# A cross-attention and ternary feed-forward kernel: one VectorE copy becomes a transfer, two element-wise steps move to ScalarE, and all queues are reordered

**Profile.** How to read it: one execution, slowest core, us unless ns; L and a number is a source line. 1 busy time by engine, 2 the same in 40 slices (tenths; PEclk the granted TensorE clock), 3 DMA queues, 4 the chain that set the end, 5 groups by cost and what they waited for, 6 DMA issues and landing times.

```text
span 343.2 us, 6142 instructions
## 1 busy us (share of the span) xinstructions
PE 287.7 (84%) x2028; PEld 164.8 (48%) x2028; DVE 271.9 (79%) x520; ACT 244.8 (71%) x352; POOL 207.2 (60%) x383
## 2 busy tenths in 40 slices
PE   0355598687978988999899989998999999989994
PEld 0333255454435653575456535654566446534441
DVE  3698858899999998998999899989777556585541
ACT  1647779889899868686788678876883797577810
POOL 8060313655327891698469846985578737975880
PEclk9975569999999999999999999999999999999999
DMA  4797699993395229962994299429621401233546
GB/s 146 186 272 284 130 196 389 183 272 64 121 158 109 45 45 196 220 80 58 214 204 79 44 196 236 62 49 183 139 63 31 96 0 31 32 82 59 123 83 175
DMA packets 108398, 45.79 MB, mean 133 GB/s; under 512 B 99536, under 2 KB 99536, under 8 KB 107856
## 3 DMA queue, kind: packets, MB, share of 16 engines
q1 hardware_dynamic: 108368, 45.41, 61.1%
HBM read 17.05 MB, written 4.19 MB: 62 GB/s over the span
## 4 chain that ended last, share of the span: by engine, by line
PE 33%; POOL 28%; DVE 15%; issue 10%; ACT 6%; DMA 5%; SPq 3%; POOLq 0%; DVEq 0%; ACTq 0%
PE ps_f L1188 9%; POOL pT L583 7%; DVE neg_max L1575 5%; PE ps_q L1119 5%; PE ps_f L1207 4%; POOL h_int L544 3%; DMA k_stack<-k_src 2%; SPq L346 2%; ACT pT L832 2%; PE ps_f L1190 2%; PE ps_s L1081 2%; POOL x_mid L594 2%; PE ps_s L1078 2%; PE ps_s L1104 2%; POOL inv_h L527 2%
## 5 line engine op out<-in xcount | busy, mean ns | idle before, releaser
L583 POOL TENSOR_SCALAR_AFFINE_SELECT pT<-pT 128x256 f32<-128x256 f32 x128 | 55.9, 463 | 35.1 <-ACT pT L832 33.5
L1575 DVE TENSOR_REDUCE neg_max<-ps_s 128x6 f32<-128x768 f32 x64 | 60.7, 952 | 13.6 <-PE ps_s L1081 13.3
L832 ACT ACTIVATE pT<-ps_s,exp_scale 128x768 f32<-128x768 f32 x64 | 57.7, 901 | 17.8 <-PE ps_s L1105 16.5
L1188 PE MATMUL ps_f<-w_sign,yT 128*128 128x512 f16 x256 | 65.7, 379 | 3.1 <-ACT yT L792 1.6
L1119 PE MATMUL ps_q<-pT,v_aug 128*64 128x256 f32 (+1 forms) x512 | 56.0, 344 | 2.7 <-POOL pT L583 2.3
L814 ACT ACTIVATE h<-ps_f,dq_y 128x512 f32<-128x512 f32 x64 | 43.0, 686 | 14.1 <-PE ps_f L1190 12.5
L1207 PE MATMUL ps_f<-w_sign,hT 128*128 128x512 f16 x192 | 45.2, 379 | 0.0
L1119 PEld LDWEIGHTS ps_q<-pT,v_aug 128*64 128x64 f32 x512 | 31.8, 138 | 25.4 <-issue 9.4
L1665 DVE TENSOR_REDUCE amax_h<-h 128x1 f32<-128x1024 f32 x32 | 38.4, 1210 | 3.0 <-ACT h L814 2.8
L841 ACT ACTIVATE oT<-ps_q 128x256 f32<-128x256 f32 x64 | 24.3, 381 | 22.8 <-PE ps_q L1119 22.7
L1076 PE MATMUL ps_s<-k_stack,q_stack 96*128 96x128 f16 x128 | 29.8, 232 | 11.1 <-DVE neg_max L1575 6.9
(11 more groups left out here) (136 smaller groups left out, 567.8 us busy)
## 6 DMA issues: line engine op xcount, KB each, us to landing
v_in<-in_ctx SPq DMA_DIRECT2D x8, 512.0 KB, 5.2
x_in<-in_x SPq DMA_DIRECT2D x8, 512.0 KB, 4.7
out_y<-y_out SPq DMA_DIRECT2D x16, 256.0 KB, 2.3
h<-in_w1T SPq DMA_DIRECT2D x2, 1024.0 KB, 7.6
h<-in_w2T SPq DMA_DIRECT2D x2, 1024.0 KB, 8.5
h_int<-in_w1T SPq DMA_DIRECT2D x1, 1024.0 KB, 7.7
hT<-in_w1T SPq DMA_DIRECT2D x1, 1024.0 KB, 5.3
h_int<-in_w2T SPq DMA_DIRECT2D x1, 1024.0 KB, 13.3
```

What stands on the lines that cost most here:

```text
L583: last = pool.affine_select(out=diag, in_=diag, pattern=[[0, 2], [1, P]], compare_op=ALU.is_ge, fill=0.0, base=0, channel_multiplier=-1)
L832: act.activation(pT[p % 4][:], ps_s[0][:, :, 0:CAUSAL], ACT.Exp, scale=exp_scale[n % 2][:]).then_inc(exp_done, 1)
L1188: pe.matmul(ps_f[k % 2][:, :], yT[:, c, t, :], w1_sign[:, c, cols], start=c == 0, stop=False)
L1575: dve.tensor_reduce(neg_max[:, :, 2 * p:2 * p + 2].rearrange("p s h -> p h s"), bank[:, :, 0:CAUSAL].rearrange("p h (s k) -> p h s k", k=P ...
```

**Starting point.**

| | before |
|---|---|
| median of 3 runs | 347.16 us (345.16 to 347.32) |
| profiled execution, its own time | 344.97 us |
| its span in the profile | 343.2 us |
| busy TensorE (matmul) | 287.7 us, 84% |
| busy VectorE | 271.9 us, 79% |
| busy ScalarE | 244.8 us, 71% |
| busy GpSimd | 207.2 us, 60% |
| 16 DMA engines, hardware queue | 61.1% |

**Computes.**

```python
# x, ctx: (8, 256, 512) float32; 16 heads of 32; inner width 2048
x = x + tanh(g_xattn) * mha(layernorm(x), ctx, ctx)     # causal softmax attention, k = v = ctx
x = x + tanh(g_ffn) * ffn(layernorm(x))

def bit_linear(x, w, b):
    x_norm = x / sqrt(mean(x * x) + 1e-6) * dim ** -0.5
    scale = 127 / clip(max(abs(x_norm)), 1e-5)           # one scale for each row
    x_q = clip(round(x_norm * scale), -128, 127) / scale
    return x_q @ (sign(w) * mean(abs(w))).T + b

ffn(h) = bit_linear(gelu(bit_linear(h, w1, b1)), w2, b2)
```

**Patch.** For batches 2 to 7, `spread_max` on VectorE only copies the turned maxima from PSUM to `maxT`, and SyncE's queue sends one transfer that spreads them over the 16 heads of `q_stack`. ScalarE takes over `copy_v` from GpSimd, and the subtraction of the mean (`centre`) from VectorE, which now only negates the means and finds the largest value. The written orders of all queues change: the first loads, the first three batches, the loop body and the end.

```diff
# SyncE
+            def spread_max(n):
+                sp.wait_ge(max_copied, n - BY_DMA + 1)          # BY_DMA = 2
+                sp.dma_start(q_stack[n % 2][PARTS * HD:P, :, :],
+                             maxT[PARTS * HD:P, None, :].to_broadcast((2 * H, H, S))
+                             ).then_inc(max_spread, 16)
...
             load_x(0)
+            load_x(1)
+            load_weights(0)
+            load_v(1)
             load_gates()
-            load_x(1)
-            load_v(1)
+            load_x(2)
             turn_qk(0, 0)
             turn_qk(0, 1)
-            load_weights(0)
-            load_rows()
-            load_x(2)
             load_weights(1)
-            load_v(2)
             load_weights(2)
-            turn_qk(1, 0)
-            turn_qk(1, 1)
             load_weights(3)
             load_weights(4)
+            turn_qk(1, 0)
+            load_v(2)
+            turn_qk(1, 1)
...
                 turn_qk(n + 1, 0)
+                spread_max(n)
                 if n + 2 < B:
+                    load_v(n + 2)
                     load_x(n + 2)
-                    load_v(n + 2)
+                store(f - 1, 0)
                 turn_qk(n + 1, 1)
-                store(f - 1, 0)
-                store(f - 1, 1)
                 move_h(f, 0)
                 move_h(f, 1)
+                store(f - 1, 1)
# GpSimd, the loop and the end
-            def copy_v(n):
...
-                copy_v(n)
...
             mask_probs(7, 7)
-            add_b2(6)
-            add_residual(7, 0)
             add_residual(7, 1)
-            rms_gain(5, 1)
             add_residual(7, 2)
+            round_h(5, 1)
             add_residual(7, 3)
-            rms_limit(5, 1)
             gain_of_y(7)
+            add_b2(6)
# ScalarE
+            def centre(n):
+                act.wait_ge(mean_y_ready, n + 1)
+                if n:
+                    act.wait_ge(y_int_ready, NT * n)
+                for t in range(NT):
+                    act.activation(xc[:, t, :], x_mid[n % 3][:, t, :], ACT.Identity,
+                                   bias=neg_mean[:, t:t + 1]).then_inc(xc_ready, 1)
+            def copy_v(n):
+                act.wait_ge(v_loaded[n % 2], 16 * (n // 2 + 1))
+                if n == 0:
+                    act.wait_ge(consts_made, 6)
+                    act.wait_ge(tanh_done, 1)
+                else:
+                    act.wait_ge(pv_ready, PAIRS * n)
+                act.activation(v_aug[:, :, :, 0:HD], v_in[n % 2][:], ACT.Copy,
+                               scale=tanhs[:, 0:1]).then_inc(v_ready, 1)
...
                 turn_y(f, 0)
                 copy_dq(f)
+                copy_v(n)
                 gelu(f, 0)
...
                 exp(n, 0)
+                centre(n - 1)
                 exp(n, 1)
# TensorE: scores(n, 0), then shifted(n, 0)
-                    pe.wait_ge(max_ready, 2 * n - 1)
+                    if n <= BY_DMA:
+                        pe.wait_ge(max_ready, 2 * n - 1)
+                    else:
+                        pe.wait_ge(max_copied, n - BY_DMA)
...
-                    pe.wait_ge(max_ready, 2 * n + 1)
+                    if n >= BY_DMA:
+                        pe.wait_ge(max_spread, 16 * (n - BY_DMA + 1))
+                    else:
+                        pe.wait_ge(max_ready, 2 * n + 1)
# VectorE
             def spread_max(n):
                 dve.wait_ge(max_turned, n + 1)
+                if n >= BY_DMA:
+                    if n > BY_DMA:
+                        dve.wait_ge(max_spread, 16 * (n - BY_DMA))
+                    dve.tensor_copy(maxT[PARTS * HD:P, :], maxT_ps).then_inc(max_copied, 1)
+                    return
...
             def y_centre(n):
-                for t in range(NT):
-                    order.mark(dve.tensor_scalar(xc[:, t, :], x_mid[n % 3][:, t, :], mv_y[:, t, 0:1],
-                                                 None, ALU.subtract))
-                order.wait()
+                dve.wait_ge(xc_ready, NT * (n + 1))
                 order.mark(dve.tensor_reduce(amax_y[:], xc[:], AX.X, ALU.max, apply_absolute_value=True))
...
                 row_max(n, 7)
                 split_max(n)
-                scale_exp(n + 1)
-                y_stats(n - 1)
-                y_centre(n - 1)
                 spread_max(n)
+                y_stats(n - 1)
+                largest_h(f, 0, 0)
                 row_max(n + 1, 0)
-                largest_h(f, 0, 0)
+                largest_h(f, 0, 1)
```

More of the change, by code:

```diff
@@ L54 @@
 KEYS_AT = 2
+BY_DMA = 2
 WB = 4
@@ L255, in build @@
         max_ready = sem("max_ready")
+        max_copied = sem("max_copied")
+        max_spread = sem("max_spread")
         shifted_ready = sem("shifted_ready")
@@ L264, in build @@
         stats_y = sem("stats_y")
+        mean_y_ready = sem("mean_y_ready")
+        xc_ready = sem("xc_ready")
         gain_y_ready = sem("gain_y_ready")
@@ L685, in _ @@
                 add_residual(n, 3)
-            add_b2(5)
[L688 to L692, removed]
+                rms_back(f, 1)
+            gain_of_y(6)
+            rms_gain(5, 0)
+            rms_limit(5, 0)
+            mask_probs(7, 0)
+            add_b2(5)
             mask_probs(7, 1)
             mask_probs(7, 2)
+            round_h(5, 0)
             mask_probs(7, 3)
             mask_probs(7, 4)
+            rms_back(5, 0)
+            add_residual(7, 0)
+            split_dq(6)
+            rms_gain(5, 1)
             mask_probs(7, 5)
-            split_dq(6)
-            round_h(5, 0)
+            rms_limit(5, 1)
             mask_probs(7, 6)
-            rms_back(5, 0)
             mask_probs(7, 7)
-            add_b2(6)
-            add_residual(7, 0)
-            add_residual(7, 1)
-            rms_gain(5, 1)
-            add_residual(7, 2)
-            add_residual(7, 3)
-            rms_limit(5, 1)
-            gain_of_y(7)
+            add_residual(7, 1)
+            add_residual(7, 2)
+            round_h(5, 1)
+            add_residual(7, 3)
+            gain_of_y(7)
+            add_b2(6)
             rms_back(5, 1)
-            round_h(5, 1)
             split_dq(7)
@@ L845, in _ @@
             keep_k(0, 0)
+            take_weights(0)
+            q_high(1)
             keep_k(0, 1)
             tanh()
-            take_weights(0)
-            q_high(1)
+            copy_v(0)
+            take_weights(1)
             k_high(1)
-            take_weights(1)
+            sum_weights(2)
+            sign_weights(2)
             exp(0, 0)
-            sum_weights(2)
+            sign_weights(3)
             exp(0, 1)
+            sign_weights(4)
             exp(0, 2)
-            sign_weights(2)
+            keep_oT(0, 0)
@@ L872, in _ @@
-            sum_weights(3)
-            exp(1, 0)
+            sign_weights(5)
             keep_oT(0, 6)
             keep_oT(0, 7)
+            copy_v(1)
+            exp(1, 0)
+            sum_weights(4)
             exp(1, 1)
-            sign_weights(5)
             exp(1, 2)
+            sign_weights(6)
             exp(1, 3)
             keep_oT(1, 0)
+            keep_oT(1, 1)
             exp(1, 4)
-            keep_oT(1, 1)
+            centre(0)
             exp(1, 5)
-            sign_weights(6)
@@ L885, in _ @@
             keep_oT(1, 2)
+            keep_oT(1, 3)
             exp(1, 6)
-            keep_oT(1, 3)
+            sum_weights(5)
             keep_oT(1, 4)
+            keep_oT(1, 5)
             exp(1, 7)
-            sum_weights(4)
-            keep_oT(1, 5)
             sign_weights(7)
             keep_oT(1, 6)
-            sum_weights(5)
             keep_oT(1, 7)
+            q_high(3)
+            k_high(3)
+            copy_dq(0)
             turn_y(0, 0)
-            copy_dq(0)
-            q_high(3)
+            turn_y(0, 1)
@@ L899, in _ @@
             gelu(0, 0)
             gelu(0, 1)
-            k_high(3)
+            copy_v(2)
+            gelu(0, 2)
+            gelu(0, 3)
             square(0, 0, 0)
-            gelu(0, 2)
-            turn_y(0, 1)
-            gelu(0, 3)
+            gelu(0, 4)
             copy_part()
-            gelu(0, 4)
+            gelu(0, 5)
             square(0, 0, 1)
-            gelu(0, 5)
             gelu(0, 6)
+            gelu(0, 7)
             exp(2, 0)
@@ L913, in _ @@
             exp(2, 1)
-            gelu(0, 7)
             keep_oT(2, 0)
             exp(2, 2)
+            centre(1)
+            exp(2, 3)
             keep_oT(2, 1)
-            exp(2, 3)
-            square(0, 1, 1)
             exp(2, 4)
             keep_oT(2, 2)
+            exp(2, 5)
             keep_oT(2, 3)
-            exp(2, 5)
-            q_high(4)
+            square(0, 1, 1)
             exp(2, 6)
             keep_oT(2, 4)
+            exp(2, 7)
             keep_oT(2, 5)
-            exp(2, 7)
+            q_high(4)
             k_high(4)
@@ L972, in _ @@
             copy_dq(5)
+            copy_v(7)
             gelu(5, 0)
@@ L990, in _ @@
             keep_oT(7, 1)
+            square(5, 1, 0)
```

(269 more changed lines are left out.)

201 lines of the change are left out of this document (87 added, 114 removed).

**After the run.** The kernel now needs 0.8% less time.

The changed kernel takes 343.18 us (median of 8 runs, 342.66 to 344.32), the kernel before 346.2 us (8 runs): a ratio of 0.992, 95% interval 0.9895 to 0.9944. It is faster by 0.8%, about 3 us.

What follows compares the result with a forecast made beforehand. The prediction took TensorE to set the loop's pace and VectorE to be fullest early. Gains of 2 us early, under 1 us in the loop and 2.3 us at the end made some 5 us: 342 us, range 335 to 348.5.

Steps and rivals of the forecast that it cites:

- In the first batches I count 2 us: First three batches: VectorE's savings of 3.4 us (one spread, two centrings) lie largely where it is the limit; 2 us counted.
- In the loop, 0.2 us gained a batch: Loop: the saving is off TensorE's path, so 0.2 us a batch, under 1 us in all.
- lighter neighbours can only shorten TensorE's 1.6 us of waiting: Loop: TensorE is busy 38.37 of 40 us, so lighter neighbours can give back only about 1.6 us of waiting.
- ScalarE's new work, estimated at 2.1 us a batch: ScalarE gets an estimated 2.1 us a batch and has room, busy 30.96 of 40 us in the loop.
- At the end, 2.3 us, since the addition of b2 leaves the chain: End: GpSimd's addition of b2 (2.34 us), just before the last residuals, goes behind them in the new order; 2.3 us.
- The rival, a transfer that lands too late: Maxima transfer lands after the covering feed-forward matmuls: 2 us waiting in six batches, about 354 us; slower by over 1%: 0.15.
- The likeliest of the three outcomes, faster by over 1%: Whole kernel: faster by over 1%, given a chance of 0.54.
- the one that was given 0.31: Whole kernel: time within 1% of the kernel before, given a chance of 0.31.

**Why the prediction was right in direction and range, and where its sum was wrong.**

**The main cause.** The kernel is 0.8% faster because the new division of work and the new order of the queues were put in together; each half alone makes it slower. With the three moves undone and the new order kept the kernel took 1.044 times the kernel before; with the moves put into the old order 1.060 times; with both 0.992. Inside the new order the moves to ScalarE are each needed: undoing the centring alone costs 1.5% (1.0074 against 0.992), v's copy alone 2.0% (1.0114); undoing the transfer alone costs 0.4% (0.996), and there the intervals overlap. So the 3 us are not the sum of three savings: the new order costs some 16 us by itself, and in it the moves win some 18 us back. The figure for the moves in the old order holds for the places in which they were tried; others were not.

**"In the first batches I count 2 us": right place, too small.** The lead at batch 3 (how much earlier its first exponential starts) is 4.9 us. The prediction took VectorE for the limit there, and half of the lead does come in a stretch in which VectorE is busy 3.3 us less and the gaps between TensorE's matmuls shrink from 7.6 to 5.3 us. It priced VectorE's removed steps by their own length. In the new order, the transfer undone alone delays batch 3 by 2.6 us, the centring undone alone by 1.4 and v's copy undone alone by 3.1, and all three undone by 9.3; without them the new order is 4.4 us later at batch 3 than the old one. The prediction gave v's copy no share, and it is the largest of the three. What it holds up in these batches is not known.

**"In the loop, 0.2 us gained a batch": wrong in sign.** From batch 3's to batch 7's first exponential the old kernel takes 139.0 us and the new one 141.9. The step that failed is that lighter neighbours can only shorten TensorE's 1.6 us of waiting. The order decides those waits too: the gaps between TensorE's matmuls add up to 1.6 us in one period (from one batch's first exponential to the next) before, and to 2.1 us after. The new kernel waits 0.8 us in a period for ScalarE's copy of the turned y and 0.7 us for GpSimd's masks, the old one 0.7 us for GpSimd's parts of y's scales and 0.2 us for the masks. The new order alone runs at 36.8 us a period against the old kernel's 35.1, and the moves bring it back to 35.6 only. v's copy brings 0.8 us of that: while GpSimd copies v, a VectorE cast of 32 columns for which TensorE waits takes 1.02 us instead of 0.18. The centring brings 0.3, the transfer nothing. ScalarE's new work, estimated at 2.1 us a batch, measured 2.6 (two centrings of 709 ns and a copy of 1136 ns).

**"At the end, 2.3 us, since the addition of b2 leaves the chain": the size came, but not by that step alone, and it was given back ahead of it.** From the last exponential to the end the new kernel needs 48.8 us instead of 51.2, which is 2.4 us less. But the addition stands in its new place also with all three moves undone (51.0 us) and with the centring alone undone (51.9 us), and there nothing is gained: the addition, 2.35 us, then runs beside VectorE's two subtractions, which take 2.55 us instead of the 0.80 they took in the chain before. So the gain needs the addition's new place and the centring on ScalarE together (1.32 us in the chain); what the addition's place is worth by itself was not tried. That the forecast of this stretch came so near is therefore partly luck.

Ahead of it batch 7's exponentials take 14.3 us instead of 11.9. The new order of the end does this: they take 11.9 us in the three other kernels that keep the old end and 14.0 to 17.3 in the five others that have the new one. In the trace GpSimd now does the rounding and scaling of feed-forward 5 between batch 7's masks, where the old order did much of it behind them. That this is what stretches them is argued from the trace; the one step that was taken out, another addition of b2 of 2.35 us, shortened them by 0.3 us only.

**The rival, a transfer that lands too late, did not occur beyond 0.4 us.** One wait of TensorE, 0.37 us for batch 2, may be the transfer's; from batch 3 on there is none. It did occur with the same moves in the old order: there the first transfer was issued at 106.1 us, the matmul that needs it started 4.2 us later, and TensorE had waited 7.8 us.

**The sum.** 5 us were forecast, 3.0 measured (2.0 between the two profiled spans: 4.9 - 2.9 - 2.4 + 2.4). The forecast of 342 us came near to 343.18 because two errors, a start that gained more than forecast and a loop that lost, partly cancelled, with batch 7's exponentials on the losing side. The likeliest of the three outcomes, faster by over 1%, did not come: 0.8% lies in the one that was given 0.31.

**What to carry to other kernels.**

Moving work between engines and rewriting the queues are one change: try each half alone before believing a price for either, since here both alone were 4 to 6% slower. The price of an operation on GpSimd includes what it does to VectorE's operations beside it: look for short VectorE steps whose time in the profile is several times their usual one, because this shows as busy time and not as a wait. A long step that leaves the chain of waits saves little if it then runs beside a step that it holds up: here it stretched two subtractions from 0.80 to 2.55 us.

**What the runs showed of the hardware that was not expected.**

- VectorE and GpSimd held each other up for the length of whole instructions. v's copy on GpSimd (1.13 us) stretched a VectorE cast from 0.18 to 1.02 us, and the addition of b2 (2.35 us) stretched two subtractions from 0.96 us, their mean before, to 2.55. The other way round, with v's copy alone back on GpSimd, one such copy took 2.08 us, having started 0.44 us after VectorE's copies into q_stack. The Trainium skill, on its page "SBUF — State Buffer", section "Who interferes with whom", states that a VectorE instruction in a mode that uses two ports shares one pair of them with GpSimd, that whichever issues first holds the pair for its whole instruction while the other fully blocks, and that casts and `tensor_scalar` steps can enter such a mode under conditions. These traces agree in the blocking, with the cast ending 0.02 us after the copy; the mode itself does not show in them.
- The same page and section of the Trainium skill says that ScalarE never waits on anyone there. The trace agrees: ScalarE's 16 centrings took 707 to 712 ns each, wherever they stood.
- SyncE's queue passed a wait on to a transfer that had no part in it: with v's copy alone on ScalarE in the old order, a load of v was issued 6.7 us later than before, and the load of x right behind it (0.05 us after v's issue ended) 5.8 us later, for which VectorE then waited.
- TensorE's granted clock from 20 to 40 us was 0.54 of full speed on average before, near the lower of its two levels (1.2 of 2.4 GHz), and 0.71 after; in the 20 us ahead it was 1.00 in both, with TensorE busy for 5.5 us before and 2.4 after. The new order without the moves had 0.72 there and no lead at batch 3 (145.5 us), so this stretch's clock does not make the lead by itself. At batch 1 the lead was 1.4 us; the 2.4 us up to batch 2 came at a clock of 1.00 in both kernels, and the last 1.1 up to batch 3 at 0.95 after against 1.00 before.
